# Layer two's relation queries loaded in fifths over the first 18 steps of the edge loop

## The edit

The loads of the queries become single pieces. The first chunk's five go out ahead of the loop; the other twenty go out inside SyncE's steps 0 to 17, two each in steps 0 and 1 and one each in the rest. PE waits for chunk c at step 6c and no longer at step 4c. POOL's memsets move behind the gathers of steps 0 and 1, and the waits for them move to where the cleared tiles are first used. (`SUBS` is 5, `CHUNKS` 5, `G` 4, `RING` 4.)

```diff
+    ARRIVE = 6
+    LOADS = [0, 2, 4] + list(range(5, SUBS * (CHUNKS - 1) + 1))
...
-            pool.memset(low[:, :], -BIG).then_inc(blank, 1)
-            pool.memset(neg[:, :], -BIG).then_inc(blank, 1)
...
+            def clear():
+                pool.memset(low[:, :], -BIG).then_inc(blank, 1)
+                pool.memset(neg[:, :], -BIG).then_inc(blank, 1)
...
             def gather(n, s, unit):
                 if not within(n, L1.steps):
                     return
+                if isinstance(n, int) and n == 2:
+                    clear()
                 pool.wait_ge(idx_ready, n + 1)
...
-            def load_queries(c):
+            def load_queries(c, j):
                 b = slice(c * BC, (c + 1) * BC)
-                for j in range(SUBS):
-                    sp.dma_start(q1[:, :].rearrange("p (b j c) -> p b j c", j=SUBS, c=3 * D)[:, b, j, :],
-                                 net.q1_parts.rearrange("(b q) c -> q b c", q=P * R)
-                                 [j * GROUP * R:j * GROUP * R + P, b, :]).then_inc(q_loaded[c], 16)
-
-            sp.wait_ge(blank, 7)
+                sp.dma_start(q1[:, :].rearrange("p (b j c) -> p b j c", j=SUBS, c=3 * D)[:, b, j, :],
+                             net.q1_parts.rearrange("(b q) c -> q b c", q=P * R)
+                             [j * GROUP * R:j * GROUP * R + P, b, :]).then_inc(q_loaded[c], 16)
...
             for n in range(2):
                 load_rows(n, n)
-            for c in range(CHUNKS):
-                load_queries(c)
+            for j in range(SUBS):
+                load_queries(0, j)
+            later = [(c, j) for c in range(1, CHUNKS) for j in range(SUBS)]
 
             def load_borders(c):
 
+                if isinstance(c, int) and c == 0:
+                    sp.wait_ge(blank, 7)
...
             def step(n, s, unit):
                 if within(n + 2, L1.steps):
                     load_rows(n + 2, s + 2)
+                if isinstance(n, int):
+                    for c, j in later[LOADS[n]:LOADS[n + 1]] if n + 1 < len(LOADS) else ():
+                        load_queries(c, j)
...
         def _(dve):
-            dve.wait_ge(blank, 7)
...
+                if isinstance(n, int) and n == RING + 1:
+                    dve.wait_ge(blank, 7)
...
-                if isinstance(n, int) and n % RING == 0 and n // RING < CHUNKS:
-                    pe.wait_ge(q_loaded[n // RING], 16 * SUBS)
+                if isinstance(n, int) and n % ARRIVE == 0 and n // ARRIVE < CHUNKS:
+                    pe.wait_ge(q_loaded[n // ARRIVE], 16 * SUBS)
```

More of the change, by code:

```diff
@@ L1588, in edges1 @@
     SEQ = 2 * PART
-    assert BC * CHUNKS == NB and TURN <= SUBS * BC
+    ARRIVE = 6
+    LOADS = [0, 2, 4] + list(range(5, SUBS * (CHUNKS - 1) + 1))
+    assert BC * CHUNKS == NB and ARRIVE * G <= SUBS * BC and len(LOADS) <= ARRIVE * (CHUNKS - 1) + 1
     with ExitStack() as ctx:
@@ L1661, in _ @@
         def _(pool):
-            pool.memset(low[:, :], -BIG).then_inc(blank, 1)
-            pool.memset(neg[:, :], -BIG).then_inc(blank, 1)
[L1664 to L1669, removed]
+            def clear():
+                pool.memset(low[:, :], -BIG).then_inc(blank, 1)
+                pool.memset(neg[:, :], -BIG).then_inc(blank, 1)
+                pool.memset(keep[:, :], 1.0).then_inc(blank, 1)
+                pool.memset(vr[:, :, :], 0.0).then_inc(blank, 1)
+                pool.memset(summit[:, :], -BIG).then_inc(blank, 1)
+                pool.memset(gross[:, :], 0.0).then_inc(blank, 1)
+                pool.tensor_copy(place[:, :].rearrange("p (a s) -> p s a", s=2),
+                                 net.ident[0:SEQ + 1, 0:SEQ].rearrange("p (s a) -> p s a", s=2)).then_inc(blank, 1)
             def gather(n, s, unit):
```

## The program it belongs to

```python
for r in range(R):
    mask = edge_types == r
    q = jnp.einsum('eh,khd->ekd', x_dst, W_Q[r])
    k = jnp.einsum('eh,khd->ekd', x_src, W_K[r])
    v = jnp.einsum('eh,khd->ekd', x_src, W_V[r])
    logits = (q * k).sum(-1) / scale + attn_bias[r][None, :]
    masked_logits = jnp.where(mask[:, None], logits, NEG)
    max_v = jax.ops.segment_max(masked_logits, dst, num_segments=n)
    ...
    exp_l = jnp.where(mask[:, None], jnp.exp(masked_logits - max_v[dst]), 0.0)
    sum_exp = jax.ops.segment_sum(exp_l, dst, num_segments=n)
    attn = exp_l / (sum_exp[dst] + 1e-12)
    out = out + jax.ops.segment_sum(attn[:, :, None] * v, dst, num_segments=n)
```

## The kernel as it stood

| | |
|---|---|
| median of 3 runs | 2717.98 us (2707.56 to 2720.45) |
| the profiled execution's own time | 2718.62 us |
| its span | 2717.0 us |
| PE busy | 2068.3 us (76%) |
| DVE busy | 1862.2 us (69%) |
| POOL busy | 1760.4 us (65%) |
| layer two's gathers on POOL | 912, 887.0 us busy |
| layer two's edge loop begins | at about 1394.7 us of the span |

### Profiler output for the unedited kernel

The page is one execution under the profiler, slowest core; times in us unless marked ns, Lnnn a source line. Parts: engine busy times, 40 slices in busy tenths (PEclk is TensorE's granted clock), DMA queues, the critical chain, the costliest instruction groups (busy, mean ns, idle before and its releaser), DMA issues. The chain is left out here.

```text
span 2717.0 us, 50554 instructions
## 1 busy us (share of the span) xinstructions
PE 2068.3 (76%) x11733; PEld 1681.4 (62%) x11735; DVE 1862.2 (69%) x4150; ACT 507.5 (19%) x1655; POOL 1760.4 (65%) x1796
## 2 busy tenths in 40 slices
PE   2489889989999999974844777788777777777752
PEld 1388888888889888864523555555555555555532
DVE  3577776655655555556644787887887887888844
ACT  2200000000000000016731122222222222222123
POOL 1577777777777777720033777777777777777713
PEclk9655555565555555567876677767677777777765
DMA  3544444444444444440796666666566666666621
GB/s 85 161 120 118 116 122 123 128 127 126 126 127 128 127 123 130 133 69 1 250 317 186 159 160 156 155 159 158 155 159 158 155 159 158 157 158 157 156 46 53
DMA packets 276405, 377.66 MB, mean 139 GB/s; under 512 B 70962, under 2 KB 213903, under 8 KB 276353
## 3 DMA queue, kind: packets, MB, share of 16 engines
q0 software_dynamic: 84816, 235.59, 33.0%
q1 hardware_dynamic: 187952, 139.66, 18.5%
q10 hardware_dynamic: 3588, 1.84, 0.3%
HBM read 320.87 MB, written 56.04 MB: 139 GB/s over the span
## 5 line engine op out<-in xcount | busy, mean ns | idle before, releaser
L1679 POOL DMA_INDIRECT kv_<-kv,idx_ x912 | 887.0, 973 | 311.5 <-issue 297.8
L1165 POOL DMA_INDIRECT kv<-kv,idx x808 | 819.7, 1015 | 270.6 <-issue 222.8
L1273 PE MATMUL psum<-msg,oh 128*128 128x128 f32 x1616 | 611.1, 481 | 48.3 <-issue 33.4
L2011 PE MATMUL psum<-q,oht_ 128*128 x2736 | 356.4, 254 | 258.8 <-DVE prod_ L1858 232.2
L2011 PEld LDWEIGHTS psum<-q,oht_ 128*128 128x128 bf16 x2736 | 259.4, 103 | 382.6 <-issue 323.9
L1273 PEld LDWEIGHTS psum<-msg,oh 128*128 128x128 f32 x1616 | 425.8, 322 | 70.4 <-issue 70.2
L1275 PEld LDWEIGHTS psum<-msg,oh 128*128 128x128 f32 x1616 | 430.0, 325 | 0.0
L1220 DVE TENSOR_TENSOR prod<-kv,psum 128x512 f32<-128x512 f32 x202 | 138.9, 688 | 338.9 <-DMA kv<-kv,idx 335.4
L2042 PE MATMUL psum<-msg_,oh_ 128*48 128x144 f32 x1824 | 356.0, 362 | 13.4 <-issue 9.3
L1263 PE MATMUL psum<-q,oht 128*128 x2424 | 314.9, 295 | 53.2 <-DVE prod L1220 51.4
L1275 PE MATMUL psum<-msg,oh 128*128 128x8 f32 x1616 | 343.5, 286 | 0.0
(11 more groups left out here) (305 smaller groups left out, 2095.7 us busy)
## 6 DMA issues: line engine op xcount, KB each, us to landing
rows_<-key_rows SPq DMA_DIRECT2D x228, 128.0 KB
rows<-local_rows SPq DMA_DIRECT2D x202, 128.0 KB, 3.2
table<-out_ SPq DMA_DIRECT2D x228, 78.8 KB
kv<-qkv SPq DMA_DIRECT2D x25, 660.0 KB
kv_<-kv,idx_ POOLq DMA_INDIRECT x912
kv<-kv,idx POOLq DMA_INDIRECT x808
q_parts<-q_parts SPq DMA_DIRECT2D x25, 480.0 KB
q<-q_parts SPq DMA_DIRECT2D x25, 480.0 KB, 9.8
```

Of the source, the lines that this page charges most:

```text
L1165: pool.indirect_dma_start(kv[:, s, i, :], None, net.kv0, bass.IndirectOffsetOnAxis(ap=idx[:, s, i:i + 1], axis=0))\
L1273: pe.matmul(net.psum[:, cols(blocks[i] * D, D)], oh[:, s, i, :], msg[:, s, i, 0:D], start=False, stop=False, skip_group_check=True)
L1679: pool.indirect_dma_start(kv[:, s, i, :], None, net.kv1, bass.IndirectOffsetOnAxis(ap=idx[:, s, i:i + 1], axis=0))\
L2011: last = pe.matmul(ps[:, i * D:(i + 1) * D], oht[:, o, i * P:(i + 1) * P], q1[:, cols(groups[i] * (3 * D) + part * D, D)], start=(part == ...
```

## A guess before measuring

The prediction took POOL's descriptor work to pace layer two's edge loop. Closing its hole gave -34.1 + 0.3 = -33.8 us, the memsets cancelling and 0 to 8 us allowed for late gathers: 2685 us, range 2676 to 2699.

## Measured

The kernel now needs 1.3% less time.

| | before | after |
|---|---|---|
| median | 2717.48 us (2707.56 to 2720.45, 4 runs) | 2682.16 us (2679.41 to 2685.12, 4 runs) |
| ratio | | 0.9872, 95% interval 0.9856 to 0.9889 |
| span of the profiled execution | 2717.0 us | 2677.8 us |
| first and last gather of layer two start | 1396.1, 2593.5 | 1395.1, 2554.0 |
| from the last gather to the end | 123.5 us | 123.8 us |

The kernel is 35.3 us faster by the medians. By the profiled executions it is 39.2 us: the first gather is 1.0 us earlier, the stretch of 912 gathers is 1158.8 us and no longer 1197.4 us (38.5 us), and the tail is 0.3 us longer.

A forecast was written before the change was run, and what follows sets the result against it.

The forecast's parts named there:

- The main cause, a hole of 34.13 us in POOL's gathers: Layer two's edge loop start: POOL's one stop, awaiting a message that frees a buffer, would close, giving back 34.1 us.
- out near 1406: Step 2's key rows, behind five query loads at 1.94 us each, would be issued near 1406, before at 1445.6.
- the moved memsets cancel: POOL's memsets of about 1.3 us move behind eight gathers, with no net effect on the time.
- The timing of the ninth step's gather: Loop start: step 5's gather lands near 1430, first buffer is free near 1433, before POOL wants it near 1436.
- The allowance of 0 to 8 us for late gathers: Twenty later loads, one per 5.1 us step, add 94 GB/s to 157, under 337; 0 to 8 us allowed.
- The rival: Dealt loads delay gather landings 2 us or more; POOL stops each step for 18 steps: about 2715 us; within 0.5%: 0.04.
- the usual space of 0.3: Between POOL's gather issues: 0.30 us remains where the hole was, so 0.3 us is set against the 34.1 us.

## Afterwards

### Why the prediction was right

The forecast was 2685 us and faster; the kernel took 2682.16 us, 35.3 us under before's 2717.48.

**The main cause, a hole of 34.13 us in POOL's gathers, held.** POOL sets the pace of layer two's edge loop with four gathers a step, each 0.95 us and 0.30 us apart, and in the kernel before it paused once, from 1435.9 to 1470.0. Twenty-five query loads held the sync queue for 48.6 us, the key rows of step 2 stood behind them until 1445.55, DVE waited 36.06 us for those rows and made no messages, and no gather buffer came free. After the change the rows go out at 1401.15 and POOL doesn't pause. The prediction had them out near 1406, from the burst's 48.6 / 25 = 1.94 us per load; the five loads ahead of them held the queue for only 6.14 us, 1.23 us each, and the error was on the safe side. The time follows the hole:

| kernel | hole in POOL's gathers | median, against before |
|---|---|---|
| before | 34.13 us | 0 |
| changed, all twenty later loads in step 0 | 29.18 us | -0.3 us |
| changed, four loads a step | 13.61 us | -20.6 us |
| before, key rows issued by ScalarE past the burst | 3.04 us | -33.1 us |
| changed, memsets and waits put back | none | -34.7 us |
| changed | none | -35.3 us |

(The changed kernel is set against 2717.48 us, the median of the kernel before beside it, the others against 2717.03 us, the same kernel's median beside them.)

**It was the order in the sync queue, and neither the bytes nor the other parts of the change.** With the burst of 25 loads kept and only the key rows and flags of steps 2 to 15 issued by ScalarE, the kernel took 2683.9 us, though the DMA engines were just as saturated (334 to 337 GB/s). With the memsets and PE's later waits kept as changed and the twenty loads put back into one burst in step 0, it took 2716.78 us. With the memsets and the waits for them put back alone it took 2682.33 us. PE's later waits were never taken back alone in the changed kernel. The kernel with ScalarE's key rows has PE's early waits and came within 1.8 us of the changed one, which is less than the spread of the runs, so they are worth little.

**That the moved memsets cancel held for the time.** Their 1.3 us stand either ahead of the gathers or behind the first eight, and both orders took the same time (2682.33 and 2682.16 us). They don't cancel in the margin, which in one trace of each is about 2.0 us with them behind and about 0.15 us with them ahead.

**The timing of the ninth step's gather, the first that needs a freed buffer, held, in part by luck.** The prediction put the landing of step 5's gather at 1430, the first free buffer at 1433 and POOL's need of it at 1436. The trace has 1431.04, 1433.6 and 1436.37. The 1430 was reckoned as 1425, where step 5's last gather starts, plus 5.4 us, which had been counted from the end of step 0's last gather. From the end of step 5's, 1425.9, the same 5.4 us give 1431.3, nearer to what was measured. The prediction let DVE follow the gathers, and left out that PE could not begin until the first five query pieces had landed. PE waited for them until 1410.65, 5.5 us past the landing of step 0's gather. DVE made this up by step 3, where it waited 1.51 us for that step's gather; for step 5's, after the first softmax, it waited only 0.26 us, so its own work was nearly the later of the two. The message came 2.8 us before the gather, and in the four traces in which POOL stood for a message it went on 0.8 us after the message was done, so the margin is about 2.0 us in a start that lasts 40. The dealing isn't generous: at four loads a step the kernel took 2696.41 us.

**The allowance of 0 to 8 us for late gathers was too wide, and one reason behind it was wrong.** The prediction added one load per 5.1 us step, 94 GB/s, to the settled 157 GB/s and saw room. In fact SyncE runs ahead of the steps at first: the engines moved 332 to 335 GB/s from 1415 to 1435, the rate that the burst also reached. No loss shows: step 5's gather landed 5.1 us after its last issue ended, no later than the 5.4 us of step 0's in the burst before, and POOL didn't pause. The rival, that gathers landing 2 us or more later would return nearly all of the gain, was therefore nearer than argued, with 2.0 us of margin, but didn't come about.

**The 39.2 us between the two profiled spans is no second gain.** Without their holes the gather stretches of the six traces last from 1158.7 to 1163.4 us, and the loop is entered anywhere from 1392 to 1401; the kernel before, with 1163.2 us, is at the long end and the changed one, with 1158.8 us, at the short end. The medians' 35.3 us, with an interval of about 30 to 39 us, agrees with the forecast's 33.8 us, the hole of 34.1 less the usual space of 0.3.

### What to carry to other kernels

Look for one long pause in the engine that sets a loop's pace; follow it back from the buffer that it waits for to the transfer at the end, and then ask what was issued ahead of that transfer on the same queue. A resident table needed over many steps should be issued behind the small transfers that each of the next steps needs, in pieces that fit the step; if it can't be cut, issue the small transfers from another engine's queue. Then check the margin in the trace, since here five loads ahead and one or two a step left about 2.0 us of slack (0.15 us with POOL's memsets ahead of the loop), while four a step opened a hole of 13.61 us.

### What the runs showed of the hardware

The burst held back the engine that issued it, and not its neighbour. In the saturated start one query load held SyncE for 48.6 / 25 = 1.94 us before the change and 55.40 / 25 = 2.2 us with the key rows on ScalarE, while ScalarE issued a key-row load in 0.33 to 0.39 us in the same stretch. Those rows, 128 KB each, also arrived while the burst still stood in the sync queue, and DVE waited for none of them. This is as the Trainium skill has it (DMA: Bandwidth & Descriptors, Queues, rings and completion order): each DMA engine takes turns between the queues that have work. The Trainium skill also says (DMA: Bandwidth & Descriptors, Issuing engines are not separate DMA queues) that using several engines saves only the issuing time, which is usually small against the transfer. The run differs for small transfers that would stand behind a long burst: the issuing time that they were spared was the burst's whole 48.6 us, and the second queue was worth 33.1 us. Here the measurement decides.

The burst also held what came behind it on its queue. In that run SyncE's stores of finished rows went out only at 1450.04, once the burst was out, though ScalarE had copied the first rows out by 1438.9; four output buffers took up the delay but for one wait of 0.69 us by ScalarE.
